# Which projection groups run ahead of a tile's gate/up blocks: seven of keys and queries, or three of them and four of values

## The edit

The order of the 24 groups of tiles 2 to 7 is now a list. The lead takes groups 0, 1, 2 (keys and queries) and 16 to 19 (values); key/query groups 3 to 15 and value groups 20 to 23 follow among the blocks, at the same blocks as before. PSUM banks go by place in that list. The weight loads on GpSimd's queue and the rotations on VectorE follow the groups: three loads instead of seven are issued behind the groups of the lead, and the rotations of pairs 1 and 2 go to the blocks behind their groups. Tiles 0 and 1 keep their order.

```diff
+ORDER = [0, 1, 2, 16, 17, 18, 19] + list(range(3, 16)) + [20, 21, 22, 23]
+PLACE = {g: k for k, g in enumerate(ORDER)}
-SLOT = {(22 * k) // 16: LEAD + k for k in range(NQKV - LEAD)}
+SLOT = {(22 * k) // 16: ORDER[LEAD + k] for k in range(NQKV - LEAD)}
...
-    return QKV_BANK_1[i] if t == 1 else QKV_BANK[i]
+    return QKV_BANK_1[i] if t == 1 else QKV_BANK[PLACE[i]]
...
# TensorE, qkv(t, i)
-                if i == 5 and t > 1:
-                    e.wait_ge(G["r1"], 8 * (t - 1) + 7)
-                if i == 6 and t > 1:
-                    e.wait_ge(G["r1"], 8 * (t - 1) + 8)
+                if t > 1 and PLACE[i] in (5, 6):
+                    e.wait_ge(G["r1"], 8 * (t - 1) + PLACE[i] + 2)
...
-                elif i >= 8 or t == 1 and i == 7:
-                    if i - 4 < 16:
-                        e.wait_ge(G["qk_ev"], 16 * t + i - 3)
+                elif t == 1 and i >= 7 or t > 1 and PLACE[i] >= 8:
+                    last = i - 4 if t == 1 else ORDER[PLACE[i] - 4]
+                    if last < 16:
+                        e.wait_ge(G["qk_ev"], 16 * t + last + 1)
                     else:
-                        e.wait_ge(G["v_ev"], 8 * t + i - 19)
+                        e.wait_ge(G["v_ev"], 8 * t + last - 15)
...
# TensorE, the lead (ScalarE's evictions change in the same way)
-                    qkv(t + 1, 0)
+                    qkv(t + 1, ORDER[0])
                 transp(t, 3)
-                    qkv(t + 1, 1)
+                    qkv(t + 1, ORDER[1])
                 outp(t, 3)
-                    qkv(t + 1, 2)
-                    qkv(t + 1, 3)
-                    qkv(t + 1, 4)
+                    for k in range(2, 5):
+                        qkv(t + 1, ORDER[k])
                 y_transp(t, 3)
-                    qkv(t + 1, 5)
-                    qkv(t + 1, 6)
+                    for k in range(5, LEAD):
+                        qkv(t + 1, ORDER[k])
...
# VectorE, rope_among and the lead
-                if hc == 0 and t > 1:
-                    rope_cos(t, 2)
-                    rope_sin(t, 2)
...
                     rope_sin(t + 1, 0)
-                    rope_cos(t + 1, 1)
-                    rope_sin(t + 1, 1)
...
# GpSimd, loads issued in the lead
-                    for i in range(3, LEAD + 3):
+                    for i in range(3, 6):
                         qk_load(t + 1, i)
```

More of the change, by code:

```diff
@@ L623, in on_scalar @@
                 if nxt:
-                    qkv_out(t + 1, 0)
+                    qkv_out(t + 1, ORDER[0])
                 t_out(t, 3)
                 if nxt:
-                    qkv_out(t + 1, 1)
-                    qkv_out(t + 1, 2)
+                    qkv_out(t + 1, ORDER[1])
+                    qkv_out(t + 1, ORDER[2])
                 rstd_1(t, 3)
                 if nxt:
-                    qkv_out(t + 1, 3)
+                    qkv_out(t + 1, ORDER[3])
                 ty_out(t, 3)
                 if nxt:
-                    qkv_out(t + 1, 4)
-                    qkv_out(t + 1, 5)
-                    qkv_out(t + 1, 6)
+                    for k in range(4, LEAD):
+                        qkv_out(t + 1, ORDER[k])
                 for hc in range(HC):
```

## The computation

```python
qkv = x @ W_qkv
q, k, v = jnp.split(qkv, 3, axis=-1)
bq = to_bhwnd(q) * dh ** (-0.5)
bk = look_around(to_bhwnd(k), LOOK_BACKWARD, LOOK_FORWARD, float(PAD_VALUE), axis=2)
bv = look_around(to_bhwnd(v), LOOK_BACKWARD, LOOK_FORWARD, float(PAD_VALUE), axis=2)
bq = bq * jnp.cos(q_freqs) + rotate_half(bq) * jnp.sin(q_freqs)
bk = bk * jnp.cos(freqs) + rotate_half(bk) * jnp.sin(freqs)
sim = jnp.einsum('bhwid,bhwjd->bhwij', bq, bk)
...
out = jnp.einsum('bhwij,bhwjd->bhwid', attn, bv)
...
x = _layernorm(x + _L0_attn_ref(x, L0_attn_W_qkv, L0_attn_W_out), axis=-1)
# feed-forward: h = silu(x @ wg.T) * (x @ wu.T); out = h @ wd.T  (hidden size 3072, weights scaled integers)
x = _layernorm(x + _L0_ffn_ref(x, L0_ffn_w_gate, L0_ffn_w_up, L0_ffn_w_down), axis=-1)
```

## Baseline

| | |
|---|---|
| time, median of 3 runs | 1634.37 us (1633.29 to 1640.18) |
| profiled execution: its time / span of the slowest core | 1630.52 / 1629.0 us |
| TensorE matmul (PE) busy | 1546.2 us, 95% |
| VectorE (DVE) / ScalarE (ACT) / GpSimd (POOL) busy | 624.5 / 504.2 / 220.1 us |
| GpSimd's DMA queue, share of 16 engines | 62.8% |
| chain that ended last | PE 89%, DMA 5%, issue 2%, DVE 2%, ACT 2% |
| gate/up tile load: count, size in SBUF, median from issue to landing | 180, 512 KB, 6.5 us |
| key/query tile load: the same | 112, 256 KB, 6.9 us |
| granted TensorE clock, mean of the cores | 0.985 to 0.991 of full |

### Profiler output for the unedited kernel

How to read it: one execution, slowest core, us unless ns; L and a number is a source line. 1 busy time by engine, 2 the same in 40 slices (tenths; PEclk the granted TensorE clock), 3 DMA queues, 4 the chain that set the end, 5 groups by cost and what they waited for, 6 DMA issues and landing times.

```text
span 1629.0 us, 24414 instructions; the slowest of 8 cores (1622.4 to 1629.0 us)
## 1 busy us (share of the span) xinstructions
PE 1546.2 (95%) x9008; PEld 743.2 (46%) x9152; DVE 624.5 (38%) x1037; ACT 504.2 (31%) x721; POOL 220.1 (14%) x412
## 2 busy tenths in 40 slices
PE   6789999999999999999999999999999999997998
PEld 2344445444454444544445444554445444453443
DVE  0743216522264323642146321663216532263123
ACT  1532234322333223432233322442224322342110
POOL 5112220111101111011110111101120011100100
PEclk9899999999999999999999999999999999999999
DMA  9999994497825978179672887539875497612961
GB/s 153 208 152 187 180 151 86 92 169 131 127 73 107 166 128 137 40 140 165 115 126 58 153 148 125 106 64 168 141 120 92 86 161 131 108 42 51 142 103 52
DMA packets 83635, 198.87 MB, mean 122 GB/s; under 512 B 11712, under 2 KB 20032, under 8 KB 83520
## 3 DMA queue, kind: packets, MB, share of 16 engines
q0 software_dynamic: 64896, 161.51, 62.8%
q1 hardware_dynamic: 18624, 35.81, 6.1%
HBM read 325.19 MB, written 16.78 MB: 210 GB/s over the span
## 4 chain that ended last, share of the span: by engine, by line
PE 89%; DMA 5%; issue 2%; DVE 2%; ACT 2%; DVEq 0%; POOL 0%; ACTq 0%; POOLq 0%
PE sc L418 39%; PE dn L338 20%; PE dn L387 7%; PE dn L251 5%; PE pvb L251 4%; PE pvb L258 3%; PE dn L258 3%; DMA gu<-wgu_d 2%; PE sc L251 2%; DMA qk<-wqk_d 2%; PE sc L299 2%; PE pvb L318 1%; ACT y_fm L547 1%; PE pvb L365 1%; DMA wv<-wv_d 1%
## 5 line engine op out<-in xcount | busy, mean ns | idle before, releaser
L418 PE MATMUL sc<-y_fm,gu 128*128 128x512 bf16 x2801 | 637.1, 380 | 10.8 <-DMA gu<-wgu_d 4.8
L418 PEld LDWEIGHTS sc<-y_fm,gu 128*128 128x128 bf16 x2880 | 281.8, 98 | 351.1 <-issue 17.2
L751 DVE TENSOR_TENSOR h_sb<-pt,sc 128x512 bf16<-128x512 bf16 x192 | 132.0, 688 | 651.9 <-PE sc L418 624.1
L338 PE MATMUL dn<-wd,h_sb 128*128 128x512 bf16 x1477 | 336.1, 379 | 10.9 <-ACT y_fm L547 5.9
L573 ACT ACTIVATE pt<-sc,consts 128x512 bf16<-128x512 f32 x192 | 131.9, 687 | 321.0 <-PE sc L418 320.9
L338 PEld LDWEIGHTS dn<-wd,h_sb 128*128 128x128 bf16 x1536 | 144.4, 98 | 171.5 <-issue 4.9
L873 POOL DMA_DIRECT2D gu<-wgu_d x180 | 95.2, 529 | 691.2 <-PE sc L418 658.6
L538 ACT ACTIVATE pt<-sc,consts 128x1024 f16<-128x1024 f32 x112 | 129.7, 1201 | 169.4 <-PE sc L299 169.2
L387 PE MATMUL dn<-wo,attn_fm 128*128 128x512 f16 x512 | 118.2, 385 | 2.6 <-ACT attn_fm L543 2.6
L865 POOL DMA_DIRECT2D qk<-wqk_d x112 | 59.8, 538 | 366.5 <-PE sc L251 232.8
L732 DVE SCALAR_TENSOR_TENSOR r<-dn,consts,y_tm 128x512 f32<-128x512 f32 x64 | 48.1, 751 | 128.7 <-PE dn L338 128.7
(11 more groups left out here) (109 smaller groups left out, 1087.7 us busy)
## 6 DMA issues: line engine op xcount, KB each, us to landing
gu<-wgu_d POOLq DMA_DIRECT2D x180, 512.0 KB, 6.5
qk<-wqk_d POOLq DMA_DIRECT2D x112, 256.0 KB, 6.9
out_tm<-r SPq DMA_DIRECT2D x32, 512.0 KB, 2.6
rotb<-qraw SPq DMA_DIRECT2D x232, 64.0 KB, 4.9
x<-x_fm POOLq DMA_DIRECT2D x16, 512.0 KB, 13.6
xt<-x_tm POOLq DMA_DIRECT2D x30, 256.0 KB, 6.2
wd<-wgu_d POOLq DMA_DIRECT2D x12, 512.0 KB, 14.2
wd<-wd_d POOLq DMA_DIRECT2D x24, 256.0 KB, 11.1
```

The costliest lines, as they stand in the source:

```text
L338: mm = e.matmul(out=bank(D_BANK[p]), lhsT=h_sb[:, hc * TILE + w * 128:hc * TILE + (w + 1) * 128], rhs=wd[:, hc * 1024 + half * 512:hc * 10 ...
L418: mm = e.matmul(out=bank(b0 + part), lhsT=wt[:, part * 1024 + dc * 128:part * 1024 + (dc + 1) * 128], rhs=y_fm[:, dc * TILE:(dc + 1) * TIL ...
L751: e.tensor_tensor(out=h_sb[:, hc * TILE:(hc + 1) * TILE], in0=a_sb[hc % 2], in1=bank(2 * (hc % 2) + 1), op=ALU.mult).then_inc(G["h"], 1)
```

## Timing with the edit

Run time went down by 1.0%.

The changed kernel takes 1620.3 us (median of 6 runs) against 1634.98 us for the kernel before (median of 6): the ratio is 0.9898, 95% interval 0.9881 to 0.9916, so it is about 1.0% faster.

The account below looks back on a forecast made before the run. The prediction took TensorE to bound the kernel, 1546.2 of 1629.0 us busy. About 14 us gained in the leads, with 3 us given back in the blocks, made net 11 to 14: 1621 us, 0.8% less, range 1613 to 1632.

Parts of the forecast that it names:

- the waits set the length of the lead: Ahead of a tile's gate/up blocks: key/query groups wait for weights, 13.4 us in 11 places; resident value groups there avoid transfer waits.
- the sixth and seventh groups are the ones that wait: In the lead's seven key/query groups with three buffers, the sixth waited 0.41 us and the seventh 1.90 us for weights.
- The rotation of the second pair: VectorE's second rotation, which ScalarE's seventh eviction waited for, leaves the lead too; no separate size given.
- The size, 14 us: Gain in the leads, between the waits' 13.4 us and the whole idle time, 16.3 us; some idle belongs to transposes and stays.
- 3 us given back by new waits in the gate/up blocks: Four weight loads per tile move into blocks 8 to 12; at most a few waits there, about 1 us per two tiles.
- The feared way to the other side, 1651 us: Late gate/up tiles in saturated blocks: two waits a tile up to 2.6 us, 31 us less the 14 gained; no chance given.
- The prediction's net gain: Over the kernel: about 14 us gained in the leads, 3 us given back in the blocks, net 11 to 14 us.

## Looking back

### Why the prediction was right

It named 1621 us, 0.8% faster; the kernel takes 1620.3 us, 1.0% faster. The main cause is the one it gave: in the lead, TensorE waited for key/query weights at the sixth and seventh of seven groups. There are three buffers, each refilled only when its group has run, so for the last groups of the lead little more than two groups of 1.73 us lie between a load's issue and its use, while a load takes 6.9 us in the median from issue to landing. In one lead of core 2 before the change, the loads for the sixth and seventh group were issued at 897.41 and 899.13 us:

```profile
897.41 0.53 POOL L865 DMA_DIRECT2D qk<-wqk_d  x1 [4.65 <-PE sc L251]
899.13 0.53 POOL L865 DMA_DIRECT2D qk<-wqk_d  x1 [1.20 <-PE sc L251]
```

Their groups began 3.8 and 5.8 us later, at 901.17 and 904.96 us, when the weights had come. With resident value weights at those places the waits are gone. The six leads shrink from 117.7 to 102.0 us in the mean of the eight cores, and the time falls by 14.7 us.

- **That the waits set the length of the lead: right.** In the old order, with only the weights of groups 3 to 6 replaced by resident ones and with loads, evictions and rotations left where they were, the kernel took 1619.5 us against 1637.3 us (ratio 0.9904), and each lead of core 2 took 16.94 us, as after the change. Neither the order as such nor the shift of the loads is needed for the gain.
- **That the sixth and seventh groups are the ones that wait: right.** With two value groups instead of four, in the last two places, the ratio was 0.9908. The five groups with loaded weights in front of them hardly waited: on core 2 one wait of 0.56 us remained in the six leads.
- **The rotation of the second pair, which was named beside the waits as leaving the lead too: it is worth nothing.** Moving it did take a wait off ScalarE (19.1 us over core 2's span, gone after the change), but TensorE did not wait for that eviction. In the run with resident weights the old order of rotations was kept, ScalarE's wait for them was longer still (32.8 us on core 2), and the whole gain was there.
- **The size, 14 us, taken between the sum of the wait rows (13.4 us) and six times the idle time of one lead (16.3 us): too low, by about 2 us.** The leads gave back 15.7 us in the mean of the cores, 16.7 on core 2. The sum of the wait rows falls short of the loss. A wait row is counted from the modelled end of the matmul before. The seventh group of the lead above began 2.06 us after the sixth's 1.73 us were up, and its row says 1.90; the sixth began 0.57 us late, and its row says 0.41: 0.16 us each, 1.8 us for 11 waits. The rest on core 2 is mostly one slow group (1.4 us) behind a wait in the last lead. The idle time of the whole stretch, 6 x 2.71 = 16.3 us, was the better estimate.
- **3 us given back by new waits in the gate/up blocks: wrong, none was.** The four loads did go into blocks where the DMA was busy already: its share rose from 0.95 to 1.01 and from 0.74 to 0.84, and a gate/up load took 7.0 us in the median instead of 6.5 on core 2. But the stretches between the leads, blocks and attention together, take 882.0 us in both kernels, and in the blocks of tiles 1 to 6 no core waited for gate/up weights. A gate/up load is issued two blocks ahead of its use. In these tiles no two neighbouring blocks are both without a projection group, so two blocks take 8.6 or 10.4 us, more than the load's 7.0 us. Without projection groups they take 6.9 us; that is tile 7, where waits are seen in both kernels.
- **The feared way to the other side, 1651 us, from two late gate/up loads a tile at 2.6 us each:** it did not come. The 2.6 us were read off a wait in tile 0's blocks, at 191 us, which says nothing of the blocks that took the loads.
- **That 1621 came so near is in part luck.** The prediction's net gain was 11 to 14 us, and 1621 takes 13.4 off, near the upper end. The leads gave 1.7 us more than its 14, and the blocks took back none of its 3; against that, the first lead began 0.9 us later in the mean, in parts of the program that the change doesn't touch. That start varies by several microseconds from core to core (295.6 to 303.1 us in the two profiled executions), so it is not shown to be a cost of the change.

The slow group goes with TensorE's clock. In the three longest of the 48 leads before the change the granted clock was 0.76 of full over 7 us, and the seventh group, behind a wait of 2.03 to 2.32 us, took 2.73 to 3.57 us instead of 1.89. The Trainium skill says, on its page "TensorE: Matmul & The Clock Gate", section "HAM oscillation — how this bites in real kernels", that a wait for a transfer between groups of matmuls can drop TensorE's clock, so that the next group runs slowly. These three leads agree; in two others the seventh group waited 2.02 and 2.05 us and the clock stayed at 1.00, so the length of the last wait alone does not decide it.

### What to carry to other kernels

Where groups with loaded weights and groups with resident ones may run in any order, count how many of the loaded kind follow each other. The first few run from what was loaded ahead; then, with three buffers, a load has only two groups to land in (here 3.5 us, for loads that needed 3.8 and 5.8 us), and the next groups wait. Put the resident groups where the ring of buffers has run dry; here two in the last two places were enough. And a stretch with a DMA share near 1 is not by itself a danger to loads moved into it: ask whether each load still lands before its use (here 7.0 us against 8.6 or 10.4). Price such a danger from a wait in that stretch, not from the longest wait of the whole kernel.

### What the runs showed of the hardware

The price of a wait was sometimes more than the wait. Before the change, in the last lead of core 2, two waits followed each other as in the others, 0.54 and 2.03 us, and the eight matmuls behind them took 3.28 us instead of 1.89; the timeline of TensorE and the busy time by stretch (the last three numbers are granted clock, DMA share and GB/s) show why:

```profile
1293.77 1.89 PE L251 MATMUL dn<-x,qk 128*128 128x512 f16 x8 [0.54 <-DMA qk<-wqk_d]
1297.68 3.28 PE L251 MATMUL dn<-x,qk 128*128 128x512 f16 x8 [2.03 <-DMA qk<-wqk_d]
```

```profile
1295.00:1302.00 7.00, 4.75 (x16) 1.77 (x15) 1.39 (x2) 1.17 (x2) 1.02 (x2) 0.76 0.85 179
1302.00:1310.00 8.00, 8.00 (x39) 3.64 (x38) 2.59 (x5) 3.24 (x4) 1.09 (x3) 1.00 0.51 72
```

The mean granted clock was 0.76 over those 7 us and 1.00 right after, that is, part of the stretch ran at 1.2 GHz and the rest at 2.4 GHz. The same happened on core 0 in the second lead (a wait of 2.32 us, then eight matmuls in 3.57 us) and on core 4 in the last: these three are the longest of the 48 leads before, 21.7, 21.6 and 21.2 us. In the lead of tile 4 on core 2, with waits of 0.41 and 1.90 us, the clock stayed at 1.00, and so it did in two leads where the second wait was as long as here: 0.88 and 2.05 us in the first lead of core 4, 0.84 and 2.02 us in the fourth of core 7. What sets them apart from the three is not shown. After the change core 2 shows no wait for key/query weights at all, and no lead of any core is longer than 17.2 us.
